# SBUF places of TensorE's operand tiles changed in a convolution and feed-forward kernel, with a new first step

**Trace summary.** How to read it: one execution, slowest core, us unless ns; L and a number is a source line. 1 busy time by engine, 2 the same in 40 slices (tenths; PEclk the granted TensorE clock), 3 DMA queues, 4 the chain that set the end, 5 groups by cost and what they waited for, 6 DMA issues and landing times.

```text
span 555.1 us, 7949 instructions
## 1 busy us (share of the span) xinstructions
PE 529.0 (95%) x2742; PEld 446.7 (80%) x2742; DVE 349.6 (63%) x547; ACT 186.3 (34%) x291; POOL 215.0 (39%) x201
## 2 busy tenths in 40 slices
PE   7559799999999999999999999999999999999994
PEld 6448688888888888888888888888888888888883
DVE  4776847475774847577574747757474775858423
ACT  4334324242322424232242423324242332423211
POOL 5643344444243444324344442335444233533220
PEclk7598999999999999999999999999999999999998
DMA  8170524142231513223141322314132232321101
GB/s 282 62 284 21 207 77 157 35 153 77 95 114 56 170 35 135 76 95 126 48 167 48 123 76 96 131 57 152 57 114 76 104 124 70 138 84 55 69 17 60
DMA packets 21036, 57.21 MB, mean 103 GB/s; under 512 B 2464, under 2 KB 2976, under 8 KB 21024
## 3 DMA queue, kind: packets, MB, share of 16 engines
q1 hardware_dynamic: 21024, 57.06, 29.5%
HBM read 40.27 MB, written 16.78 MB: 103 GB/s over the span
## 4 chain that ended last, share of the span: by engine, by line
PE 86%; DVE 4%; issue 3%; POOL 2%; DMA 2%; ACT 1%; SPq 0%; DVEq 0%; POOLq 0%
PE z_ps L267 59%; PE side L267 8%; PE conv_ps L267 7%; PE m_ps L267 7%; PE odd_ps L267 4%; DMA stage<-in_a 1%; DVE yT_lo L525 1%; DVE y L542 1%; DVE yt L550 1%; DMA x_in<-in_xc 1%; DVE wt_lo L525 1%; ACT xs_hi L405 0%; POOL wt_lo L749 0%; POOL x_keep L755 0%; POOL x_keep L723 0%
## 5 line engine op out<-in xcount | busy, mean ns | idle before, releaser
L267 PE MATMUL z_ps<-wt_hi,yT_hi 128*128 128x512 f32 x512 | 204.2, 399 | 5.4 <-DVE yT_lo L525 5.4
L739 POOL TENSOR_TENSOR x_in<-x_in 128x256 f32<-128x256 f32 x122 | 100.1, 842 | 269.6 <-DMA x_in<-in_xc 269.6
L267 PE MATMUL z_ps<-wt_lo,yT_hi 128*128 128x512 f32 x512 | 204.1, 399 | 0.0
L267 PE MATMUL z_ps<-wt_hi,yT_lo 128*128 128x512 f32 x512 | 204.0, 398 | 0.0
L267 PEld LDWEIGHTS z_ps<-wt_hi,yT_hi 128*128 128x128 f32 x512 | 97.0, 189 | 25.7 <-issue 5.6
L267 PEld LDWEIGHTS z_ps<-wt_hi,yT_lo 128*128 128x128 f32 x512 | 97.1, 190 | 23.7
L267 PEld LDWEIGHTS z_ps<-wt_lo,yT_hi 128*128 128x128 f32 x512 | 97.1, 190 | 20.0
L405 ACT ACTIVATE xs_hi<-x_in 128x768 fp32r<-128x768 f32 x62 | 52.5, 846 | 165.0 <-PE conv_ps L267 155.4
L723 POOL TENSOR_TENSOR x_keep<-x_keep,zb 128x1024 f32<-128x1024 f32 x29 | 71.5, 2466 | 33.3 <-DVE zb L572 33.3
L405 ACT ACTIVATE yT_hi<-yt 128x512 fp32r<-128x512 f32 x64 | 40.5, 632 | 119.3 <-DVE yt L550 119.3
L525 DVE TENSOR_TENSOR xs_lo<-x_in,xs_hi 128x768 fp32r<-128x768 f32 x62 | 73.0, 1178 | 3.7 <-ACT xs_hi L405 3.6
(11 more groups left out here) (67 smaller groups left out, 622.9 us busy)
## 6 DMA issues: line engine op xcount, KB each, us to landing
x_keep<-in_x SPq DMA_DIRECT2D x32, 512.0 KB, 3.8
x_in<-in_xc SPq DMA_DIRECT2D x62, 258.0 KB, 2.9
out<-x_keep SPq DMA_DIRECT2D x31, 512.0 KB, 2.6
stage<-in_w SPq DMA_DIRECT2D x4, 512.0 KB, 6.6
x_keep<-in_w SPq DMA_DIRECT2D x4, 512.0 KB, 5.6
stage<-in_xc SPq DMA_DIRECT2D x2, 258.0 KB, 6.6
zb<-in_toep SPq DMA_DIRECT2D x4, 128.0 KB, 5.2
b_rows<-in_b SPq DMA_DIRECT2D x1, 512.0 KB, 7.9
```

Of the source, the lines that this page charges most:

```text
L267: mm = pe.matmul(ps, a, b, start=(first and i == 0 and k == 0), stop=(last and i == len(pairs) - 1 and k == 2))
L739: pool.tensor_tensor(differences(t, g, s), even_blocks(t, g)[:, :, s:s + I], odd_blocks(t, g), ALU.subtract).then_inc(differences_ready, 1)
```

**Starting point.**

| what | value |
|---|---|
| time, median of 3 runs | 556.6 us (556.41 to 556.97) |
| the profiled execution | 556.98 us, span 555.1 us |
| mean granted TensorE clock | 0.978 |
| TensorE matmuls busy | 529.0 us, 95% of the span |
| VectorE busy | 349.6 us, 63% |
| ScalarE busy | 186.3 us, 34% |
| GpSimd busy | 215.0 us, 39% |
| matmuls z_ps<-wt_hi,yT_hi, 512 columns | 512, with 204.2 us busy |
| TensorE's share of the chain that ended last | 86% |

**Computes.**

```python
out = lax.conv_general_dilated(x, weight, window_strides=(1,), padding=[(4, 4)],
                               dimension_numbers=('NCH', 'OIH', 'NCH'), feature_group_count=4)
c = out + jnp.einsum('nd,od->no', cond, c_weight)[:, :, None] + bias[None, :, None]
z = jnp.einsum('bsd,od->bso', c, W) + b
u = jnp.einsum('bsd,edr->ebsr', c, A)
m = jnp.einsum('ebsr,ero,e->bso', u, B, p_scores)
norm_z = jnp.linalg.norm(z, axis=-1, keepdims=True)
norm_m = jnp.linalg.norm(m, axis=-1, keepdims=True)
gamma = jnp.minimum(0.5 * norm_z / (norm_m + 1e-06), 1.0)
x = x + z + gamma * m
```

**Patch.** It does four things. It declares W, yT, B, u and xs first, so that all begin at one place modulo 512 bytes, then a spacer of 32 bytes, then A and the Toeplitz tiles: the pairs of z (yT by W) and m (u by B) go from 32 bytes apart to the same place, and those of u (A by yT) and of the convolution (Toeplitz by xs) stay 32 bytes apart. The first step's convolution works on the blocks as loaded, with four products a group (12 matmuls for 9), without differences and sums; the sum of the Toeplitz tiles is made once, later. Low parts of the Toeplitz tiles move from GpSimd to VectorE, the order of the first step changes on all engines, and the loads of W's parts 4 to 6 are issued ahead of step 1's groups. odd_ps gets a PSUM bank of its own.

```diff
--- before.py
+++ after.py
@@ -44,23 +44,24 @@
             return ctx.enter_context(nc.semaphore(name))
 
         wt_hi, wt_lo = (sb(f"wt_{h}", [P, KT, O], F32R) for h in ("hi", "lo"))
+        yT_hi, yT_lo = (sb(f"yT_{h}", [P, 2, KT, W2 * P], F32R) for h in ("hi", "lo"))
+        pb_hi, pb_lo = (sb(f"pb_{h}", [P, O], F32R) for h in ("hi", "lo"))
+        u_hi, u_lo = (sb(f"u_{h}", [P, W2 * P], F32R) for h in ("hi", "lo"))
+        xs_hi, xs_lo = (sb(f"xs_{h}", [P, 2, 3 * ODD], F32R) for h in ("hi", "lo"))
+        _ = sb("between", [P, 8])
         a_hi, a_lo = (sb(f"a_{h}", [P, KT, ER], F32R) for h in ("hi", "lo"))
-        pb_hi, pb_lo = (sb(f"pb_{h}", [P, O], F32R) for h in ("hi", "lo"))
         toep_hi, toep_lo = (sb(f"toep_{h}", [P, G, 3, P], F32R) for h in ("hi", "lo"))
+
         row_add = sb("row_add", [P, G, N])
         b_rows = sb("b_rows", [P, O])
-
         x_in = sb("x_in", [P, 2, RAW])
         x_keep = sb("x_keep", [P, 2, W2, L])
-        xs_hi, xs_lo = (sb(f"xs_{h}", [P, 2, 3 * ODD], F32R) for h in ("hi", "lo"))
         odd_part = sb("odd_part", [P, NB, I])
         y = sb("y", [P, 2, NB, J])
         yt = sb("yt", [P, 2, NB, J])
-        yT_hi, yT_lo = (sb(f"yT_{h}", [P, 2, KT, W2 * P], F32R) for h in ("hi", "lo"))
-        u_hi, u_lo = (sb(f"u_{h}", [P, W2 * P], F32R) for h in ("hi", "lo"))
         zb = sb("zb", [P, W2, O])
         squares = sb("squares", [P, O // 2])
-        stage = sb("stage", [P, 5, RAW])
+        stage = sb("stage", [P, 4, 2 * (EVEN + ODD)])
 
         half = sb("half", [P, 2])
         ssq = sb("ssq", [P, W2, 2])
@@ -84,7 +85,8 @@
         z_ps = ctx.enter_context(nc.psum_tensor("z_ps", [P, H, BANK], F32))
         m_ps = ctx.enter_context(nc.psum_tensor("m_ps", [P, H, BANK], F32))
         conv_ps = [ctx.enter_context(nc.psum_tensor(f"conv_ps{i}", [P, 2, NB, I], F32)) for i in range(2)]
-        odd_ps = ctx.enter_context(nc.psum_tensor("odd_ps", [P, NB, I], F32))
+        odd_bank = ctx.enter_context(nc.psum_tensor("odd_ps", [P, 2, NB, I], F32))
+        odd_ps = odd_bank[:, 0, :, :]
         side = ctx.enter_context(nc.psum_tensor("side", [P, BANK], F32))
 
         toep_loaded, first_x_loaded = ([sem(f"{s}{g}") for g in range(G)] for s in ("toep_loaded", "first_x_loaded"))
@@ -97,15 +99,15 @@
 
         warm_set, consts_set, rows_summed, rows_ready = (
             sem(s) for s in ("warm_set", "consts_set", "rows_summed", "rows_ready"))
-        toep_summed, toep_hi_ready, toep_ready, w_hi_ready, w_ready, w_pool_ready = (
-            sem(s) for s in ("toep_summed", "toep_hi_ready", "toep_ready", "w_hi_ready", "w_ready", "w_pool_ready"))
+        toep_summed, sum_hi_ready, sum_ready, toep_hi_ready, toep_ready = (
+            sem(s) for s in ("toep_summed", "sum_hi_ready", "sum_ready", "toep_hi_ready", "toep_ready"))
+        w_hi_ready, w_ready, w_pool_ready = (sem(s) for s in ("w_hi_ready", "w_ready", "w_pool_ready"))
         a_hi_ready, a_ready, pb_scaled, pb_hi_ready, pb_ready = (
             sem(s) for s in ("a_hi_ready", "a_ready", "pb_scaled", "pb_hi_ready", "pb_ready"))
 
         odd_done, conv_done, u_done, z_done, m_done = (
             sem(s) for s in ("odd_done", "conv_done", "u_done", "z_done", "m_done"))
-        first_differences, differences_ready, odd_biased = (
-            sem(s) for s in ("first_differences", "differences_ready", "odd_biased"))
+        differences_ready, odd_biased = sem("differences_ready"), sem("odd_biased")
         x_hi_ready, x_lo_ready, y_hi_ready, u_hi_ready, squared = (
             sem(s) for s in ("x_hi_ready", "x_lo_ready", "y_hi_ready", "u_hi_ready", "squared"))
         conv_biased, y_turned, y_lo_ready, u_lo_ready = (
@@ -132,7 +134,9 @@
             return w_nat[k].rearrange("p (k o) -> p k o", k=2)
 
         def raw(t, g):
-            return stage[:, 1 + g, :] if isinstance(t, int) and t == 0 and g >= 2 else x_in[:, g % 2, :]
+            if isinstance(t, int) and t == 0 and g >= 2:
+                return stage[:, 3, (g - 2) * (EVEN + ODD):(g - 1) * (EVEN + ODD)]
+            return x_in[:, g % 2, :]
 
         def windows(t, g):
             return raw(t, g)[:, EVEN:RAW]
@@ -150,14 +154,18 @@
 
         def w_split(k):
             if k in POOL_W:
-                return w_pool_ready, POOL_W.index(k) + 1
+                return w_pool_ready, 2 * POOL_W.index(k) + 2
             return w_ready, k - 1 if k < 4 else k - 3
+
 
         def y_columns(v, par, g):
             return v[:, par, :, :].rearrange("p k (gp n g0 o) -> p gp g0 n k o", gp=W2, n=NB, g0=2)[:, g // 2, g % 2]
 
         def group_count(t, g):
             return 4 * t + g + 1
+
+        def odd_count(t, g):
+            return 4 * t + g - 3
 
         @block.sync
         def _(sp):
@@ -198,22 +206,22 @@
                 load_w(k)
             sp.dma_start(b_rows[:, :], ffn_b.rearrange("(a o) -> a o", a=1).partition_broadcast(P)
                          ).then_inc(b_rows_loaded, 16)
+            for k in range(4, WCH - 1):
+                load_w(k)
             for g in range(2):
                 load_group(1, g)
-            for k in range(4, WCH - 1):
-                load_w(k)
-            sp.wait_ge(x_lo_ready, 3)
+            sp.wait_ge(x_lo_ready, G)
             sp.dma_start(a_nat, ffn_a).then_inc(a_loaded, 16)
-            sp.wait_ge(w_pool_ready, 1)
+            sp.wait_ge(w_pool_ready, 2)
             load_w(WCH - 1)
-            sp.wait_ge(w_pool_ready, 2)
+            sp.wait_ge(w_pool_ready, 4)
             sp.dma_start(b_nat, ffn_bm).then_inc(b_loaded, 16)
             for g in range(2, G):
                 load_group(1, g)
             for g in range(2):
                 load_group(2, g)
             sp.wait_ge(w_ready, 3)
-            sp.wait_ge(w_pool_ready, 4)
+            sp.wait_ge(w_pool_ready, 8)
             for t in range(2):
                 for w in range(W2):
                     load_x(t, t, w)
@@ -270,10 +278,9 @@
 
             def conv(t, g):
                 pe.wait_ge(x_lo_ready, group_count(t, g))
-                if not (isinstance(t, int) and (t, g) == (0, 0)):
-                    pe.wait_ge(odd_biased, group_count(t, g) - 1)
-                if not (isinstance(t, int) and t == 0 and g < 2):
-                    pe.wait_ge(conv_biased, group_count(t, g) - 2)
+                if not (isinstance(t, int) and (t, g) == (1, 0)):
+                    pe.wait_ge(odd_biased, odd_count(t, g) - 1)
+                pe.wait_ge(conv_biased, group_count(t, g) - 2)
                 for c, ps in enumerate((odd_ps, conv_ps[g % 2][:, 0, :, :], conv_ps[g % 2][:, 1, :, :])):
                     cols = slice(c * ODD, (c + 1) * ODD)
                     mm = three(ps.rearrange("p n i -> p (n i)") if c else ps[:, :, :].rearrange("p n i -> p (n i)"),
@@ -282,6 +289,20 @@
                     if c == 0:
                         mm.then_inc(odd_done, 1)
                 mm.then_inc(conv_done, 1)
+
+            def first_conv(g):
+                pe.wait_ge(toep_ready, g + 1)
+                pe.wait_ge(x_lo_ready, g + 1)
+                if g >= 2:
+                    pe.wait_ge(conv_biased, g - 1)
+                even_hi, even_lo = (v[:, g % 2, 0:EVEN].rearrange("p (n i) -> p n i", n=NB) for v in (xs_hi, xs_lo))
+                odd_hi, odd_lo = (v[:, g % 2, EVEN:EVEN + ODD].rearrange("p (n i) -> p n i", n=NB)
+                                  for v in (xs_hi, xs_lo))
+                t0, t1 = ((toep_hi[:, g, c, :], toep_lo[:, g, c, :]) for c in (1, 2))
+                three(conv_ps[g % 2][:, 0, :, :],
+                      [(*t0, even_hi[:, :, 0:I], even_lo[:, :, 0:I]), (*t1, odd_hi, odd_lo)])
+                three(conv_ps[g % 2][:, 1, :, :],
+                      [(*t0, odd_hi, odd_lo), (*t1, even_hi[:, :, 1:], even_lo[:, :, 1:])]).then_inc(conv_done, 1)
 
             def u(f, par):
                 pe.wait_ge(y_lo_ready, 4 * f + 4)
@@ -332,25 +353,23 @@
 
             pe.wait_ge(warm_set, 1)
             keep_warm(m_ps[:, 1, :], WARM)
-            pe.wait_ge(toep_ready, 1)
-            conv(0, 0)
             pe.wait_ge(rows_loaded, 32)
             for g in range(G):
                 mm = pe.matmul(side[:, N * g:N * (g + 1)], cw_nat[:, g, :], cond_nat, start=True, stop=True)
             mm.then_inc(rows_summed, 1)
-            pe.wait_ge(toep_ready, 2)
-            conv(0, 1)
+            first_conv(0)
+            first_conv(1)
             for part in range(2):
                 first_z(0, 0, part)
             for g in range(2, G):
-                pe.wait_ge(toep_ready, g + 1)
-                conv(0, g)
+                first_conv(g)
                 first_z(0, 0, g)
-            conv(1, 0)
             first_z(1, 0, 0)
             first_z(1, 0, 1)
+            pe.wait_ge(sum_ready, 1)
+            conv(1, 0)
+            first_z(1, 0, 2)
             conv(1, 1)
-            first_z(1, 0, 2)
             first_z(1, 0, 3)
             pe.wait_ge(a_ready, 1)
             u(0, 0)
@@ -405,17 +424,17 @@
```

(126 more changed lines are left out.)

**Outcome.** Run time went down by 2.2%.

The changed kernel takes 543.98 us (543.75 to 544.78) against 556.5 us before: a ratio of 0.9777, 95% interval 0.976 to 0.9794, or 12.5 us less. Its profiled execution took 544.78 us.

The account below looks back on a forecast made before the run. The prediction took TensorE to set the time after the first step, busy throughout at 2.4 GHz. Its terms, -3 and -4 us of waits, +2 us of added matmuls and 0 for places, sum to -5 us: 551.5 us, 80% range 538 to 562.

Parts of the forecast that it names:

- a property of the moving stream that placing doesn't change: 0 us: Steady-state matmuls: the surplus of about 9% over their columns follows the columns, so the new places bring 0 us.
- The alternative it named: z and m pairs at the same place lose the 0.02 us surplus: 35 us more off, near 517; held less likely than no effect.
- -7 us of waits: TensorE's start: 3 us off the 5.38 us first yT_lo wait, 4 off the other 5.56 us ahead of two convolutions.
- +2 us for 12 more convolution matmuls: First step's convolution: 12 more matmuls cost 1.4 us at full clock, up to twice that at half, about 2.
- The reason that W's loads now go ahead of the wait: Start: loads stand in line behind a wait; issuing W's loads ahead was one reason for the shorter waits, not sized separately.

**Why the prediction was wrong.**

The prediction gave 551.5 us, 5 us less than before, all of it from the start. The direction held and 544 us lies inside its range, but it has less than half of the gain. The 12.5 us that were measured come in about equal parts from the new start, which alone brought 6.6 us, and from the new SBUF places, which alone brought 5.3 us.

**The step that failed: "a property of the moving stream that placing doesn't change: 0 us".** This was the prediction's term for the new places. A 512-column matmul cost 0.234 us and a 256-column one 0.117, both about 9% over their columns at 2.4 GHz, and from this proportion the prediction concluded that the surplus belonged to streaming as such. But the two tiles of every matmul in the kernel before lay 32 bytes apart, so the profile could not separate streaming from placing: a proportion seen under one condition says nothing about another. Main cause of the other half of the gain: with yT at the same place modulo 512 bytes as W, and u as B, a 512-column matmul falls from 233.3 to 228.9 ns on average. Per step that is 108 x 4.39 = 474 ns less, against 60 x 1.45 = 87 ns more for the 256-column ones (117.0 to 118.4); the step shrinks from 32.21 to 31.83 us. With the old places put back into the changed kernel the step is 32.21 us again and the kernel takes 550.09 us, 6.1 us more; with only the new places the kernel before takes 551.42 us instead of 556.68, 5.3 us less.

**The alternative it named was right in sign and too large.** It priced the case that the whole surplus of 20 ns goes away at 35 us. A third of it went in settled runs of z (233.2 to 226.7 ns), and less on average, because the first eight z matmuls behind a convolution still average 231.5 ns and the last one ahead of a convolution or u takes 235.0. The mechanism, as far as it is shown: the weight load of the next matmul runs while the present one streams, and the places of the tiles relative to each other decide what the matmul costs. Without the spacer, which of TensorE's operand tiles moves only A and the Toeplitz tiles by 32 bytes, the last 512-column matmuls ahead of a 256-column one went from 235.0 to 226.8 ns, though they read neither; moving all tiles by 32 bytes left the step at 31.83 us. Which two tiles have to lie at one place is not shown: with W and the Toeplitz tiles at one place but yT and xs 32 bytes off, as before the change, these last matmuls took 234.5 ns.

The Trainium skill's page "SBUF — State Buffer", section "Who interferes with whom", gives TensorE two read ports, one for the moving operand and one for weight loads, and calls them independent. The runs do not agree with two reads that take no notice of each other: with the places of W and yT a settled z matmul went from 233.2 to 226.7 ns, and with the places of A and the Toeplitz tiles, one of which is loaded while it runs, the last matmul ahead of a 256-column one went from 235.0 to 226.8. Where the two reads meet, no run shows. The Trainium skill's page "TensorE: Matmul & The Clock Gate", section "Back-to-back issue gap", gives an isolated 512-column matmul 216 ns and one in a sustained stream of weight loads and matmuls about 131. The trace does not agree with the second: with a weight load for each matmul no settled average here is below 226.7 ns. It has no isolated matmul to hold against the first.

**The start was sized too low, and one of its reasons was empty.** Forecast was -7 us of waits and +2 us for 12 more convolution matmuls. The new start alone, with the old places, brought 6.6 us instead of 5. In that run the first z starts at 14.55 us instead of 19.23, 4.7 earlier where 3 was forecast. The waits that the sum named fell about as it had them, by 6.8 us (the one for the first yT_lo from 5.38 to 3.60, the two ahead of convolutions from 5.56 to 0.55), but a new one of 2.79 us for a later yT_lo came. TensorE's granted clock in the first 60 us was 0.94 instead of 0.83, a gain for which the sum had no term. Its two levels are 1.2 and 2.4 GHz; from 15 to 30 us the mean was 0.84 with TensorE busy for 12.20 of the 15 us, where it had been 0.67 with 8.56. The two rows, before and with the new start alone (window, length, PE, PEld, DVE, ACT, POOL, clock, DMA, GB/s):

```profile
0.00:60.00 60.00, 42.78 (x229) 36.30 (x230) 39.11 (x54) 25.34 (x34) 26.93 (x28) 0.83 0.50 174
```

```profile
0.00:60.00 60.00, 46.57 (x265) 38.86 (x265) 41.57 (x59) 28.50 (x41) 22.85 (x26) 0.94 0.53 190
```

Part of the lead is given back: the first u is 9.3 us ahead, the second 7.3. The reason that W's loads now go ahead of the wait brought nothing: with the old order of loads the changed kernel takes 544.03 us. The loads did stand behind that wait until 29.8 us before, but with the new start it ends at 19.8 us and their place in line no longer matters. How the gain of the start divides between the shorter first chain, the other order of work on VectorE and GpSimd, and the clock was not tried and stays open.

**What else stays open.** Only distances of 0 and 32 bytes either way were tried, so that 512 bytes is the period is not shown here. Nor was the order of the tiles tried apart from the 32 bytes for z and m: wherever yT lies 32 bytes off W it is also declared far behind it, and wherever they share a place it is declared directly behind. A spacer of 32 bytes between W and yT in the new order would part the two. Two kernels with the high part of yT 145,440 and 106,528 bytes behind that of W, both 32 over a multiple of 512, gave the same 233.3 ns, which speaks for the remainder. Why the 256-column matmuls rank the distances otherwise (117.0 and 116.7 ns at -32, 118.4 at +32, 119.4 at 0) is not explained, nor what keeps the first z matmuls behind a change of width slow.

**What to carry to other kernels.**

Where TensorE is busy all the time at the full clock and its matmuls cost more than their columns, the SBUF places of the operand tiles are worth a try: 32 bytes in the order of declarations were worth 5 to 6 us of 557 here, with no instruction changed. Count the tiles that are loaded beside a matmul too, not only those it reads, and measure each width by itself, since 512-column matmuls were cheapest at a distance of 0 and 256-column ones at 32 bytes below. And a surplus that looks like a constant of the hardware is one only after the kernel has shown it under a second condition.

**What the hardware showed that was not expected.**

- The same z matmul of 512 columns at the full clock settles at 233.2 ns where yT and W begin 32 bytes apart modulo 512, and at 226.7 ns where they begin at the same place.
- The cheaper cost is not there at once: behind a run of 256-column matmuls the first eight z matmuls go 233, 236, 224, 231, 236, 228, 232, 231 ns (longest run of z of the changed kernel, mean of 13 steps) before they settle at 226.7.
- 256-column matmuls took 116.7 ns with the stationary tile 32 bytes below the streamed one modulo 512 and 118.4 ns with it 32 bytes above; the order of the declarations changed with it.
- A matmul's cost depends on tiles that it doesn't read: the last 512-column matmuls ahead of a 256-column one went from 235.0 to 226.8 ns when only A and the Toeplitz tiles, of TensorE's operands, moved by 32 bytes.
